# Row spectra kept whole, and a low-pass gram formed from them in 128x128 operands between the products

**Trace summary.** How to read it: one execution, slowest core, us unless ns; L and a number is a source line. 1 busy time by engine, 2 the same in 40 slices (tenths; PEclk the granted TensorE clock), 3 DMA queues, 4 the chain that set the end, 5 groups by cost and what they waited for, 6 DMA issues and landing times.

```text
span 536.6 us, 8617 instructions
## 1 busy us (share of the span) xinstructions
PE 378.2 (70%) x3153; PEld 294.4 (55%) x3153; DVE 380.9 (71%) x982; ACT 264.1 (49%) x523; POOL 280.3 (52%) x294
## 2 busy tenths in 40 slices
PE   0489999974556699999994094766566556799590
PEld 0488996944111599988983083433333225466490
DVE  4999424264957776279997948677777656999791
ACT  1467742330210387346550131688888976599000
POOL 0587998300002496899898156766666069700000
PEclk9998999788687799779997587599999996899796
DMA  8969970499920200001665000000000000000299
GB/s 234 291 159 247 285 206 1 98 220 256 421 112 0 60 2 2 0 1 55 183 174 160 1 0 1 0 1 2 0 2 0 1 1 0 1 0 1 76 285 267
DMA packets 61082, 51.03 MB, mean 95 GB/s; under 512 B 4896, under 2 KB 54480, under 8 KB 60016
## 3 DMA queue, kind: packets, MB, share of 16 engines
q1 hardware_dynamic: 61040, 50.48, 33.4%
HBM read 30.45 MB, written 16.88 MB: 88 GB/s over the span
## 4 chain that ended last, share of the span: by engine, by line
DVE 41%; PE 25%; POOL 13%; ACT 6%; issue 5%; DMA 4%; SPq 3%; DVEq 0%
PE PS L628 23%; DVE PS L1430 7%; DVE BIG L1226 5%; DVE SML L1128 5%; POOL BIG L614 3%; DVE BIG L1398 3%; POOL BIG L545 3%; DMA BIG<-BIG 3%; POOL BIG L609 2%; PE PS L632 2%; DVE SML L1412 2%; DVE BIG L1315 2%; DVE BIG L1481 2%; SPq L502 2%; POOL BIG L561 2%
## 5 line engine op out<-in xcount | busy, mean ns | idle before, releaser
L628 PE MATMUL PS<-CST,BIG 128*128 128x122 f32 (+7 forms) x996 | 134.0, 330 | 30.8 <-POOL BIG L545 22.3
L628 PEld LDWEIGHTS PS<-CST,BIG 128*128 128x128 f32 (+1 forms) x996 | 119.1, 208 | 48.6 <-issue 36.0
L632 PE MATMUL PS<-CST,BIG 128*128 128x128 f32 (+1 forms) x326 | 53.7, 312 | 73.2 <-ACT SML L382 26.8
L632 PEld LDWEIGHTS PS<-CST,BIG 128*128 128x128 f32 (+1 forms) x326 | 43.4, 188 | 94.8 <-issue 59.9
L628 PE MATMUL PS<-BIG 128*32 128x32 f32 (+2 forms) x1216 | 67.7, 391 | 18.0 <-DVE BIG L1226 13.7
L587 POOL COPY BIG<-BIG 128x512 f32<-128x512 f32 x24 | 30.1, 1296 | 80.5 <-DVE BIG L1226 72.4
L628 PEld LDWEIGHTS PS<-BIG 128*32 128x32 f32 (+1 forms) x1216 | 50.8, 229 | 33.7 <-issue 17.1
L1128 DVE BATCH_NORM_STATS2 SML<-BIG 128x6 f32<-128x128 f32 x256 | 58.8, 301 | 9.1 <-DMA BIG<-in_x 7.8
L609 POOL TENSOR_TENSOR BIG<-BIG,SML 128x512 f32<-128x512 f32 x32 | 33.3, 1041 | 47.2 <-DVE SML L1150 30.5
L545 POOL TENSOR_SCALAR BIG<-BIG,SML 128x128 f32<-128x128 f32 x72 | 44.0, 676 | 24.5 <-DVE SML L1150 24.5
L628 PE MATMUL PS<-BIG,SML 128*128 128x256 f32 (+3 forms) x214 | 49.8, 471 | 5.8 <-ACT BIG L1076 5.8
(11 more groups left out here) (207 smaller groups left out, 588.7 us busy)
## 6 DMA issues: line engine op xcount, KB each, us to landing
xn_rows<-BIG SPq DMA_DIRECT2D x8, 1024.0 KB, 9.5
BIG<-xn_rows SPq DMA_DIRECT2D x8, 1024.0 KB, 23.9
BIG<-in_x SPq DMA_DIRECT2D x32, 256.0 KB, 2.9
out_x<-BIG SPq DMA_DIRECT2D x32, 256.0 KB, 3.7
BIG<-wy_rows SPq DMA_DIRECT2D x16, 192.0 KB, 6.2
BIG<-BIG SPq DMA_DIRECT2D x16, 192.0 KB, 11.5
BIG<-in_L_conv_mixer_w SPq DMA_DIRECT2D x2, 544.0 KB, 6.1
CST<-in_const SPq DMA_DIRECT2D x1, 579.5 KB, 8.9
```

The source lines that it names most:

```text
L628: return pe.matmul(o, l, rhs, start=start, stop=stop, **k)
L632: return pe.matmul(o, i, ident[0:n, 0:n], is_transpose=True, start=True, stop=True)
```

**Starting point.**

| | before |
|---|---|
| time, median of 3 | 540.05 us |
| profiled execution: own time, span | 538.36 us, 536.6 us |
| busy: PE, DVE, ACT, POOL | 378.2, 380.9, 264.1, 280.3 us |
| mean granted TensorE clock | 0.88 |
| 16 to 75 us: PE, DVE, ACT, POOL busy, clock | 51.50, 42.77, 41.33, 50.09 us, 0.97 |
| 75 to 119 us | 40.47, 19.47, 13.67, 21.85 us, 0.88 |
| 119 to 194 us | 45.93, 55.92, 15.71, 14.91 us, 0.80 |
| wy formed on GpSimd | from 72.19 to 99.1 us |
| end of the attention (first use, DVE L1259) | 175.36 us |

**Computes.**

```python
tokens_norm = instance_norm(tokens, norm1_g, norm1_b)       # per image
k = fno_layer(tokens_norm, key_w, key_skip_w, ..., (64, 64))  # skip path: low-pass to 64x64
q = fno_layer(tokens_norm, query_w, query_skip_w, ..., (64, 64))
v = fno_layer(tokens_norm, value_w, value_skip_w, ..., (128, 128))
dprod = softmax(einsum('bhtd,bhsd->bhts', qf, kf) / scale)    # 16 heads, 32x32 tokens
attn = einsum('bhts,bhsd->bhtd', dprod, vf)
attn = fno_layer(attn, proj_w, proj_skip_w, ..., (128, 128))
attn = instance_norm(attn + tokens, attn_norm_g, attn_norm_b)
# two mixer fno_layers with norms and a gelu, a LayerNorm, and a recurrent layer follow
```

**Change tried.** The row spectra are formed with all 128 real functions (4 images to a PSUM bank instead of 7) and kept whole in BIG1, ordered by batch. The gram of the whole images is formed from them: 32 accumulating products of 128x128 a batch, of which the diagonal 32x32 blocks are used. Batch 0 lies in chunks 4 to 7, the others between the low-pass gram and the last attend. The reload of x_t into BIG1 waits for the gram, batch by batch. wy is formed on GpSimd ahead of LayerNorm; the small parameters come over ScalarE's queue; the copies of wy lie among the stores of x_h. The elementwise products are made in halves of 8 modes, 32 instead of 16. GpSimd normalises 6, 8 and then 10 images a chunk.

```diff
-LN_POOL = 9
+LN_POOL = [6, 8] + 6 * [10]
 G4 = NT // 4
 P2_T = 12
 P2_MOVE = 128
-P1_T, P1_MOVE = 7, 122
+P1_T = 4
+P1_N = NT // P1_T
 LN2_ACT = (4, 3)
 LAG_P2, LAG_M2 = 5, 7
 MIX_RING = 5
+WR_AFTER = [0, 0, 0, 0, 5, 10, 13, 16]
+XN_OUT = 4 * ["xn_0_3"] + 2 * ["xn_4_5"] + 2 * ["xn_6_7"]
...
-ROWS = [("c", k) for k in range(33)] + [("s", k) for k in range(1, 33)]
+ROWS = ([("c", k) for k in range(33)] + [("s", k) for k in range(1, 33)]
+        + [("c", k) for k in range(33, 65)] + [("s", k) for k in range(33, 64)])
...
-        u_rr, u_ri, u_ir, u_ii = [BIG1[:, 2048 * k:2048 * k + 2048].rearrange("m (n t) -> m n t", t=NT)
-                                  for k in range(4)]
+        rs = BIG1[:, :].rearrange("w (b f t) -> w b f t", b=NB, t=TB)
+        rs_f = rs.rearrange("w b f t -> w f b t")
 
 
         x_h = BIG2[:, :].rearrange("h (t w) -> h t w", w=W)
         a0 = BIG2[:, :].rearrange("h (t w) -> h t w", w=W)
+        rx = BIG2[:, 8192:12288].rearrange("f (j t) -> f j t", t=NT)
+        u_rr, u_ir, u_ri, u_ii = [tile[:, a:a + 2048].rearrange("m (n t) -> m n t", t=NT) for tile, a in (
+            (BIG2, 12288), (BIG2, 14336), (BIG2, 6144), (BIG3, 2144))]
+
+
         wr = BIG2[:, 0:6144].rearrange("p (g w k h) -> p g w k h", g=4, k=3, h=MH)
-        rx = BIG2[:, 8192:12288].rearrange("f (j t) -> f j t", t=NT)
-
-
-        rs = BIG3[:, 0:NF * NT].rearrange("w (f t) -> w f t", t=NT)
...
+        fold = BIG3[:, 11972:12004]
+        modes0_fn = BIG3[0:64, 12004:12036]
...
-        PROD_AT = [(BIG2, 8192), (BIG2, 9728), (BIG3, 10336), (BIG3, 2144),
-                   (BIG2, 6144), (BIG2, 11264), (BIG2, 12800), (BIG2, 14336)]
+        PROD_AT = [(BIG2, 6144 + 1536 * k) for k in range(6)] + [(BIG3, 10336), (BIG3, 2144)]
...
-            k = P1_N[n]
-            return copy(e, rs[:, :, P1_T * n:P1_T * n + k],
-                        PS[:, n % 4, 0:NF * k].rearrange("w (t f) -> w f t", f=NF))
+            b, t = P1_T * n // TB, P1_T * n % TB
+            return copy(e, rs[:, b, :, t:t + P1_T], PS[:, n % 4, :].rearrange("w (t f) -> w f t", t=P1_T))
...
-            for name, (a, n) in ROW_AT.items():
-                sp.dma_start(PRM[:, a:a + n], flat(t[name]).to_broadcast([128, n])).then_inc(S("prm"), 16)
-            sp.dma_start(wcp[:, 0:1088], t["proj_w"].rearrange("n o h w v -> n (o h w v)")).then_inc(S("w_in"), 16)
-            for name, a in (("value_w", 1088), ("key_w", 1376), ("query_w", 1664)):
-                sp.dma_start(wcp[:, a:a + 288], t[name].rearrange("o n h w v -> n (o h w v)")).then_inc(S("w_in"), 16)
-            sp.dma_start(wcp[:, 1952:1953], t["value_skip_w"].rearrange("o n -> n o")).then_inc(S("w_in"), 16)
-            sp.dma_start(wcp[:, 1953:1954], t["proj_skip_w"]).then_inc(S("w_in"), 16)
-            sp.dma_start(w_t, t["W"]).then_inc(S("w_in"), 16)
-            sp.dma_start(v_t, t["V"]).then_inc(S("w_in"), 16)
-            sp.dma_start(s("gamma"), t["gamma"].unsqueeze(1)).then_inc(S("w_in"), 16)
-            sp.dma_start(s("beta"), t["beta"].unsqueeze(1)).then_inc(S("w_in"), 16)
-
+            wr_next = 0
             for c in range(XC):
                 sp.wait_ge(S("ln_act"), c + 1)
                 sp.wait_ge(S("ln_pool"), c + 1)
                 tokens = slice(XR * c, XR * c + XR)
-                sp.dma_start(xn_row[:, tokens, :], x_h[:, tokens, :]).then_inc(S(f"xn_out{c}"), 16)
-            sp.wait_ge(S("wy3"), 2)
-            sp.dma_start(wy_rows, wy.rearrange("n w k h -> n (w k h)")).then_inc(S("wy_out"), 16)
-            sp.wait_ge(S("wy_out"), 16)
-            for c in range(3):
-                sp.wait_ge(S(f"xn_out{c}"), 16)
-            sp.wait_ge(S("gram"), 2)
-            for hg in range(NH // HG):
-                for n in range(HG):
-                    sp.dma_start(wr[TB * n:TB * n + TB, hg].rearrange("s w k h -> s (w k h)"),
-                                 wy_rows[HG * hg + n:HG * hg + n + 1, :].to_broadcast([TB, 3 * MW * MH])).then_inc(S("rep"), 16)
+                sp.dma_start(xn_row[:, tokens, :], x_h[:, tokens, :]).then_inc(S(XN_OUT[c]), 16)
+                if c == 2:
+                    sp.wait_ge(S("wy3"), 2)
+                    sp.dma_start(wy_rows, wy.rearrange("n w k h -> n (w k h)")).then_inc(S("wy_out"), 16)
+                if c == 4:
+                    sp.wait_ge(S("wy_out"), 16)
+                    sp.wait_ge(S("rs_filled"), 48 // P1_T)
+                    sp.wait_ge(S("xn_0_3"), 64)
+                for n in range(wr_next, WR_AFTER[c]):
+                    sp.dma_start(wr[TB * (n % HG):TB * (n % HG) + TB, n // HG].rearrange("s w k h -> s (w k h)"),
+                                 wy_rows[n:n + 1, :].to_broadcast([TB, 3 * MW * MH])).then_inc(S("rep_w"), 16)
+                wr_next = WR_AFTER[c]
 
             sp.wait_ge(S("ts"), 3)
-            sp.wait_ge(S("rx_filled"), 8)
-            sp.wait_ge(S("edge_t_filled"), 1)
             for b in range(NB):
                 for n in range(HG):
                     sp.dma_start(xrep[TB * n:TB * n + TB, b].rearrange("s w k h -> s (w k h)"),
-                                 ts[TB * b:TB * b + TB].rearrange("t w k h -> t (w k h)")).then_inc(S("rep"), 16)
-
-            sp.wait_ge(S("s_filled"), 1)
+                                 ts[TB * b:TB * b + TB].rearrange("t w k h -> t (w k h)")).then_inc(S("rep_x_01" if b < 2 else "rep_x_23"), 16)
+            for name in ("mixer_w1", "mixer_w2"):
+                a, n = ROW_AT[name]
+                sp.dma_start(PRM[:, a:a + n], flat(t[name]).to_broadcast([128, n])).then_inc(S("mixer_in"), 16)
+
+            sp.wait_ge(S("xn_0_3"), 64)
+            sp.wait_ge(S("xn_4_5"), 32)
+            sp.wait_ge(S("xn_6_7"), 32)
+            sp.wait_ge(S("rx_filled"), 8)
+            sp.wait_ge(S("edge_t_filled"), 1)
             for c in range(XC):
-                sp.wait_ge(S(f"xn_out{c}"), 16)
-            for c in range(XC):
+                if c % 2 == 0:
+                    sp.wait_ge(S("gram"), c // 2 + 1)
...
-                if c == XC - 2:
-                    pool.wait_ge(S("w_in"), 16 * SMALL_IN)
-                    for k, (wt, part) in enumerate(((w_qry, 0), (w_qry, 1), (w_key, 0), (w_key, 1))):
-                        last = pool.tensor_copy(qk_c[:, k, :, :], wt[:, :, 1:9, part].rearrange("n h w -> n w h"))
-                    last.then_inc(S("qk_c"), 1)
-                pool.wait_ge(S("ln_coef"), c + 1)
-                for n in range(XR * c, XR * c + LN_POOL):
-                    last = pool.tensor_scalar(x_h[:, n, :], x_h[:, n, :], ln_r[:, n:n + 1],
-                                              ln_b[:, n:n + 1], ALU.mult, ALU.add)
-                last.then_inc(S("ln_pool"), 1)
-
-            pool.memset(gf, 0.0).then_inc(S("gf_zero"), 1)
...
+            pool.wait_ge(S("w_in"), 16 * 6)
             wv, ps = wcp[:, 1952:1953], wcp[:, 1953:1954]
             lows = [slice(0, 8), slice(24, 32)]
+            for k, (wt, part) in enumerate(((w_qry, 0), (w_qry, 1), (w_key, 0), (w_key, 1))):
+                last = pool.tensor_copy(qk_c[:, k, :, :], wt[:, :, 1:9, part].rearrange("n h w -> n w h"))
+            last.then_inc(S("qk_c"), 1)
...
+                for n in range(XR * c, XR * c + LN_POOL[c]):
+                    last = pool.tensor_scalar(x_h[:, n, :], x_h[:, n, :], ln_r[:, n:n + 1],
+                                              ln_b[:, n:n + 1], ALU.mult, ALU.add)
+                last.then_inc(S("ln_pool"), 1)
+            pool.memset(gf, 0.0).then_inc(S("gf_zero"), 1)
+
+
+            pool.wait_ge(S("prod"), 2 * NH)
...
-                tb = slice(TB * b, TB * b + TB)
                 for q in range(q0, q1):
-                    for j in range(4):
-                        v = x_h[:, tb, 4 * q + j]
-                        last = mm(PS[TB * j:TB * j + TB, 7, tb], v, v, q == 0, q == W // 4 - 1, skip_group_check=True)
-                if q1 == W // 4:
+                    v = rs[:, b, 4 * q:4 * q + 4, :].rearrange("w f t -> w (f t)")
+                    last = mm(PS[:, 7, 128 * b:128 * b + 128], v, v, q == 0, q == 31)
+                if q1 == 32:
                     last.then_inc(S("gram"), 1)
 
             pe.wait_ge(S("basis_in"), 16)
+            pe.wait_ge(S("ffn_in"), 16 * 4)
+            pe.wait_ge(S("qk_c"), 1)
+            for k in range(4):
+                tr(PS[:, 4, 16 * k:16 * k + 16], qk_c[:, k, :, :])
+            tr(PS[:, 5, 0:128], w_t)
+            tr(PS[:, 5, 128:256], v_t).then_inc(S("wt_filled"), 1)
             for c in range(XC):
                 pe.wait_ge(S("ln_act"), c + 1)
                 pe.wait_ge(S("ln_pool"), c + 1)
-                for n in range(XR * c, XR * c + XR):
-                    g, j = n // P1_T, n % P1_T
-                    if j == 0 and g >= 4:
-                        pe.wait_ge(S("rs"), g - 3)
-                    last = mm(PS[:, g % 4, NF * j:NF * j + P1_MOVE], x_h[:, n, :], basis_on)
-                    if j == P1_N[g] - 1:
-                        last.then_inc(S("rs_filled"), 1)
```

(191 more changed lines are left out.)

27 lines of the change are left out of this document (12 added, 15 removed).

**Effect.** The edit saved 5.8% of the run time.

The kernel takes 505.25 us (median of 4 runs, 501.41 to 506.91) where the kernel before takes 539.25 us beside it: a ratio of 0.9416, 95% interval 0.9368 to 0.9465. By the ratio it is 5.8% faster; the two medians are 34.0 us apart.

What follows compares the result with a forecast made beforehand. TensorE and whatever it holds up bound the path before the products, and TensorE the attention. Gains 10 + 1.5 + 5 + 7, less 7 and 2 given back, leave 15; uncounted stalls some 4: -19, so 521 us, 80% 509 to 532.

Steps and rivals of the forecast that it cites:

- the stall of the other engines goes when gram reads neighbouring elements: Beside gram: contiguous operands end the slowing of the softmax's addition (5.88 us) and of statistics in three chunks.
- The 5 us in the softmax: Softmax: 5 us of stall, in its addition beside the old gram, were to go.
- the gram hardly gets cheaper, 128 products of 0.23 us: Gram on TensorE: 128 new products make 30 us, or 51 us at the slower rate, so hardly cheaper.
- row products (the first products behind LayerNorm) start 10 us earlier, at 77 us: End of the LayerNorm stage: row products begin near 77 us instead of 86.6, 10 us gained.
- Forming the weights wy ahead of LayerNorm: GpSimd at the start of LayerNorm: estimated 19 us without stalls, instead of 27; TensorE then starts at about 35 us.
- the wait for the stored wy goes, 1.5 us: Wait for wy_rows, counted with the row products: it disappears, 1.5 us gained.
- the first elementwise product no longer waits for copies, 7 us: First elementwise product: ts copies no longer queue behind those of wy, so its 7.01 us wait goes.
- gram between the attends makes TensorE the limit, 49 us instead of 42: First product to attention's end: 84 gram products (20 to 34 us) beside four 5.34 us attends; 7 us given back.
- the reload of x_t (the transposed images) just lands in time, 2 us for it: Reload of x_t, now waiting for gram: should just land in time, with 2 us given back.

**Why the prediction was right in its direction and too small.**

I predicted 521 us with 509 to 532 us; measured were 505.25 us. The direction was right, the size wrong: 19 us of gain against 34, a time below the whole range.

**Main cause.** The old gram read its operands with a stride of 512 bytes. With the same number of products of the same shape in the same places, but neighbouring elements, the kernel before takes 515.68 us instead of 535.38 (ratio 0.9612). That is about two thirds of the gain by the ratios (3.9 of 5.8%), and 19.7 of 34.0 us by the medians, without any of the rest of the change. The attention then ends 21.9 us earlier, of the 35.6 us of the whole change. Two things go. TensorE itself needs 20 ns instead of 71 for a 32x32 product over 128 partitions (64 of them in 1.30 instead of 4.57 us). And VectorE, ScalarE and GpSimd, which nearly stood beside it, go on: 16 statistics in 3.19 instead of 6.10 us, the softmax's addition in 0.69 instead of 5.88 us.

The Trainium skill, "SBUF — State Buffer", section "Door 1: The DMA port swizzle", says that SBUF is read in lines of 16 bytes and that each access that crosses to a new line pays. That agrees with the slower products here: 71 against 20 ns at 512 bytes, 0.46 against 0.24 us for a 128x128 product at 128 bytes.

The same page of the Trainium skill, section "SBUF: two separate sides", says that TensorE, ScalarE and VectorE's own pair of ports never wait for anyone. With the read at 512 bytes this case shows otherwise (statistics 6.10 us, ScalarE's seven rows 5.82 instead of 2.81 us), and the measurement decides.

**Step: the stall of the other engines goes when gram reads neighbouring elements.** Right. The 5 us in the softmax were 5.2.

**Step: the gram hardly gets cheaper, 128 products of 0.23 us.** The number was right (0.24 us, 31 us in all against 36.6). The reading was not: I took the 71 ns of the old product for the price of its size, when over two thirds of it was its stride. With neighbouring reads the old 512 products cost about 10 us in all, a third of the new 128. The new form is cheaper only than the strided one. Where both lie in idle time, this makes no difference to the kernel.

**Step: row products (the first products behind LayerNorm) start 10 us earlier, at 77 us.** 13.1 us, at 73.50 us. TensorE began the chunks at 32.7 us, not 35. Forming the weights wy ahead of LayerNorm took 19.4 us, as estimated. The kernel before with neighbouring reads gets there at 73.78 us too; the kernel after has gram's other batches out of the stage, but wy ahead of it. With wy formed behind LayerNorm the row products start at 64.74 us.

**Step: the wait for the stored wy goes, 1.5 us.** The wait went: ScalarE starts 0.2 us behind the first low-pass product instead of 1.6 us. But in the kernel before TensorE was in the slow low-pass products until 105.4 us anyway, so most of it was covered; this wait and these products together gave 2.0 us.

**Step: the first elementwise product no longer waits for copies, 7 us.** Right: no wait is left. With neighbouring reads alone in the kernel before, the wait was even 9.77 us and the product started at 113.03 us, while in the kernel after it starts at 102.89 us, right behind the softmax. So the earlier copies are worth 10.1 us there. But wy early is not all of that: with wy and its copies late again the product starts at 104.05 us, because LayerNorm is then done 9 us sooner. A second wait for copies, 3.74 us, comes behind the softmax. In all, wy early is worth 4.9 us at the end of the attention, and 508.87 against 505.25 us in the total, with intervals that overlap.

**Step that failed: gram between the attends makes TensorE the limit, 49 us instead of 42.** An attend is one of four sets of TensorE products with the attention weights, and the stretch meant is that from the first elementwise product to the end of the attention. This step is 12 of the 15 us that were missed: the stretch shrank from 42.2 to 36.9 us. TensorE's work was mis-sized. I had added 20 to 34 us of gram to four attends at 5.34 us. Gram took 0.23 us a product, and the attends took 3.8 us, as the granted clock of the stretch was 1.00 instead of 0.76; TensorE was busy for 34.8 us in all. And TensorE was not the limit at all. With 90 of these products left out the attention ends at 139.61 us instead of 139.74, and the kernel takes 505.86 us. The limit is VectorE. It is busy for 32.5 of the 36.9 us, and nearly all the rest is two waits of 2.02 and 2.13 us for the end of an attend, which are the same with the 90 products left out. TensorE's sum just fits beside it.

What made the stretch shorter can be read from the traces. The elementwise products are now made in halves; with whole ones the stretch takes 39.3 us, so the halves are worth 2.5 us. The other 2.8 us are 1.9 us of VectorE's wait behind the second attend (5.65 us before, 3.73 with whole products after) and about 1 us of small VectorE operations that now come behind the end of the attention.

**The clock.** Two more stages ran faster than I had counted: the 14 low-pass products in 3.58 instead of 5.59 us, the scores in 3.64 instead of 5.34 us. The clock from 75 to 119 us was 1.00 instead of 0.88. (1.00 is the level of 2.4 GHz; a share below is time at 1.2 GHz.) The new form of gram is not needed for it: the scores take 3.64 us too in the kernel before with neighbouring reads. What raised it there was not isolated, and it need not be the change. In the kernel with whole products and 90 gram products left out, the low-pass products took 5.62 us and the scores 5.34 us, though up to the low-pass products its instructions are those of the kernel after. So these 3.7 us may in part be luck of the execution that was traced.

Between the attends gram does go with a higher clock. With whole elementwise products it was 1.00 in the stretch with all of gram and 0.74 with few; over the whole span the four executions with few had 0.889 to 0.895, the four with all 0.904 to 0.920. It gained little. In the old order VectorE waits inside the stretch for a product behind the second attend, 5.65 us with an attend of 5.34 us and 3.95 us with one of 3.64 us, so 1.7 us. In the new order the stretch took 39.3 us at 1.00 and 39.4 us at 0.74, but the attend that VectorE waits for took 3.64 us in both. What a slow one would cost there was not seen.

**Step: the reload of x_t (the transposed images) just lands in time, 2 us for it.** Right for the reload, but more was given back. From the end of the attention to the mix stage it takes 8.8 us instead of 5.4, so 3.4 us. The last rows are asked for at 135.55 us, when gram is done, and ScalarE gets them at 143.46 us. With the 90 products left out they are asked for earlier and ScalarE waits for none, and this part takes 7.1 us. So the late rows cost 1.7 us. The other 1.7 us had no place in the prediction; in the kernel after and in the one with the 90 left out VectorE's small operations there run beside copies of GpSimd, and one of 128x128 takes 1.0 us instead of 0.28.

What stays open: whether the stall of the other engines comes from the stationary or the moving operand; at which stride between 128 and 512 bytes it begins; and whether the shape plays a part, as the products with 512 bytes were of 32x32 and those with 128 bytes of 128x128. None of this was tried.

**What to carry to other kernels.**

Divide the time of a matmul group by its number before taking it as the price of its shape, and look at what the other engines do beside it. Here the neighbours that stretched to twice their length or more were the plainer sign: where that happens, look at the stride of the operands first. One run in which the same products read neighbouring elements of the same tile gives that price. Before adding work to an engine in a stretch, sum the busy time of each engine there, and read which waits end last. The largest sum need not be the limit: here TensorE had 34.8 us and VectorE 32.5, and VectorE with its two waits set the time. Work that fits into the idle time of the engine that isn't the limit is free, here 90 products and some 21 us.

**What the runs showed of the hardware.**

- 32x32 float32 products of TensorE whose two operands had a stride of 512 bytes held up the three other engines: 16 statistics 6.10 instead of 3.19 us, ScalarE's seven rows 5.82 instead of 2.81, nine rows of GpSimd 6.75 instead of 3.94. With 128x128 products at 128 bytes TensorE alone was slower (0.46 instead of 0.24 us a product); VectorE's six products beside it took 5.30 us in both, ScalarE's six rows 2.42 us in both.
- The granted clock between the attends was 0.76 before, with gaps of 1 to 6 us ahead of the attends, 1.00 after with the gaps filled, and 0.91 with gram left out but the attends in halves; with whole attends and gram left out it was 0.74. An attend took 3.64 us at the higher level and up to 6.24 us below it.
- With the same instructions up to there, 14 products of 64x128 took 3.58 us in one execution and 5.62 us in another.
